# DLRM tower on one core: vector products in half-tile bursts, and row copies that stack two sample quarters on 128 partitions

### What is the reference?

```python
# B, F, D = 2048, 26, 128; 26 tables of 1000 to 125000 rows
e = jnp.stack([tbl_f[ids[:, f]] for f in range(26)], axis=1)     # (2048, 26, 128)
sd = jnp.einsum('bfd,bd->bf', e, dense)
ss = jnp.einsum('bfd,bgd->bfg', e, e)
iu, ju = jnp.triu_indices(26, k=1)
z = jnp.concatenate([dense, sd, ss[:, iu, ju]], axis=1)
h = jnp.concatenate([z, dense], axis=1)                          # (2048, 607)
h = jnp.maximum(h @ W_top1 + b_top1, 0.0)                        # 512
h = jnp.maximum(h @ W_top2 + b_top2, 0.0)                        # 256
y = h @ W_top3                                                   # (2048, 1)
```

### Which lines change?

The products of a half tile (64 samples) are done in one burst instead of two, at the places of the first and the third burst; the second and fourth places have none. In groups of two tiles the row copies put the quarters j = 0, 2 on partitions 0 to 63 and j = 1, 3 on partitions 64 to 127 (`stack` is 2), in two copies of half the elements each, so that a chunk of pairs is turned by two transposes of 128 x 117 instead of four of 64 x 117. In groups of one tile `stack` is 1, and the twelve transposes stay. The samples of a group now lie in the order j, k, q in `pairs_col` and `dense_col`, and layer 2 puts them back in the order k, j, q as it writes `h2`.

```diff
--- before.py
+++ after.py
@@ -126,6 +126,10 @@
     g_last = [g_first[g] + GROUPS[g] - 1 for g in range(len(GROUPS))]
     group_of = [g for g, w in enumerate(GROUPS) for _ in range(w)]
 
+
+    stack = [BLOCK // (3 - w) for w in GROUPS]
+    assert all(w in (1, 2) and GROUPS[g] * QUAD * stack[g] <= P for g, w in enumerate(GROUPS)) and BLOCK == 2
+
     BURSTS = 4
     AHEAD = 1
 
@@ -227,8 +231,8 @@
         picked = sb("picked", [P, 2, NH, WIDE])
         gram = sb("gram", [P, C * BLOCK * QUAD])
         pairs_row = sb("pairs_row", [P, J, PAIRS])
-        pairs_col = sb("pairs_col", [P, CH, BLOCK, J, QUAD])
-        dense_col = sb("dense_col", [P, 3, BLOCK, P])
+        pairs_col = sb("pairs_col", [P, CH, BLOCK * P])
+        dense_col = sb("dense_col", [P, 3, BLOCK * P])
         w1_dense = sb("w1_dense", [P, N1])
         w1_pairs = sb("w1_pairs", [P, CH, N1])
         w2_sb = sb("w2_sb", [P, M1, N2])
@@ -298,6 +302,15 @@
         def gram_of(g):
 
             return gram[:, 0:C * GROUPS[g] * QUAD].rearrange("p (f k q) -> p f k q", f=C, q=QUAD)
+
+        def dense_of(g):
+
+            return dense_col[:, g % 3, 0:GROUPS[g] * P].rearrange("p (j k q) -> p j k q", j=J, q=QUAD)
+
+        def pairs_row_of(g):
+
+            return pairs_row[:, :, :].rearrange("p j n -> p (j n)")[:, 0:J // stack[g] * PAIRS].rearrange(
+                "p (j n) -> p j n", n=PAIRS)
 
         def unit_ids(u):
 
@@ -453,20 +466,21 @@
             def products(t, i):
 
                 flat = vecs[:, t % X_SLOTS, :]
-                h, q0 = divmod(i * QUAD // BURSTS, QUAD // 2)
+                h, part = divmod(i, BURSTS // 2)
+                if part:
+                    return
                 if i == 0:
                     pe.wait_ge(turn_taken, group_at[t] + len(members[t]))
                     pe.wait_ge(picks_placed, t + 1)
-                if t >= 1 and q0 == 0:
+                if t >= 1:
                     pe.wait_ge(gram_taken, 2 * (t - 1) + h + 1)
-                for q in range(q0, q0 + QUAD // BURSTS):
+                for q in range(QUAD // 2):
                     for j in range(J):
                         s = QUAD * j + QUAD // 2 * h + q
                         mm = nc.tensor.matmul(gram_ps[h][QUAD * j:QUAD * j + C, q * C:(q + 1) * C],
                                               flat[:, s * V + 1:(s + 1) * V], flat[:, s * V:s * V + C],
                                               start=True, stop=True)
-                if q == QUAD // 2 - 1:
-                    mm.then_inc(gram_done, 1)
+                mm.then_inc(gram_done, 1)
 
             def rows(g, fill):
 
@@ -488,9 +502,10 @@
                     wait_taken(pe, use_at["rows", g, FILLS[-1]])
                     wait_taken(pe, use_at["rows", g, FILLS[-2]])
                 b = take_bank(use_at["pairs", g, c])
-                for j in range(J):
+                w *= stack[g]
+                for j in range(J // stack[g]):
                     mm = nc.tensor.transpose(mlp_ps[b][0:PC, j * w:(j + 1) * w],
-                                             pairs_row[0:w, j, c * PC:(c + 1) * PC], ident[0:w, 0:w])
+                                             pairs_row_of(g)[0:w, j, c * PC:(c + 1) * PC], ident[0:w, 0:w])
                 mm.then_inc(bank_full[b], 1)
 
             def layer1(g, m):
@@ -505,12 +520,12 @@
                     wait_taken(pe, use_at["pairs", g, CH - 2])
                 b = take_bank(use_at["layer1", g, m])
                 nc.tensor.matmul(mlp_ps[b][:, 0:n], w1_dense[:, m * P:(m + 1) * P],
-                                 dense_col[:, g % 3, 0:GROUPS[g], :].rearrange("p k s -> p (k s)"),
+                                 dense_col[:, g % 3, 0:n],
                                  start=True, stop=False)
                 for c in range(CH):
                     mm = nc.tensor.matmul(
                         mlp_ps[b][:, 0:n], w1_pairs[0:PC, c, m * P:(m + 1) * P],
-                        pairs_col[0:PC, c, 0:GROUPS[g], :, :].rearrange("p k j q -> p (k j q)"),
+                        pairs_col[0:PC, c, 0:n],
                         start=False, stop=(c == CH - 1))
                 mm.then_inc(bank_full[b], 1)
 
@@ -561,8 +576,10 @@
             eng.wait_ge(bank_full[b], number // 2 + 1)
             for k, f in enumerate(fill):
                 i, n = divmod(k, per)
-                src = mlp_ps[b][n * w:(n + 1) * w, i * P:(i + 1) * P].rearrange("p (j v) -> p j v", j=J)
-                op = copy(pairs_row[0:w, :, first_pair[f]:first_pair[f] + C - f], src[:, :, f:C])
+                src = mlp_ps[b][n * w:(n + 1) * w, i * P:(i + 1) * P].rearrange("p (j a v) -> p a j v", a=stack[g], v=QUAD)
+                for a in range(stack[g]):
+                    op = copy(pairs_row_of(g)[a * w:(a + 1) * w, :, first_pair[f]:first_pair[f] + C - f],
+                              src[:, a, :, f:C])
             op.then_inc(bank_taken[b], 1)
 
         @block.vector
@@ -613,12 +630,9 @@
 
             def pairs(g, c):
 
-                w = GROUPS[g]
+                n = GROUPS[g] * P
                 b = bank_ready(use_at["pairs", g, c])
-                nc.vector.tensor_copy(
-                    pairs_col[0:PC, c, 0:w, :, :].rearrange("p k j q -> p j k q"),
-                    mlp_ps[b][0:PC, 0:J * w * QUAD].rearrange("p (j k q) -> p j k q", j=J, q=QUAD),
-                ).then_inc(bank_taken[b], 1)
+                nc.vector.tensor_copy(pairs_col[0:PC, c, 0:n], mlp_ps[b][0:PC, 0:n]).then_inc(bank_taken[b], 1)
 
             def pick(t, s):
 
@@ -693,7 +707,8 @@
                     act.wait_ge(table_lo, last_in["vecs1"] + 1)
                 act.wait_ge(turned, group_at[t] + g + 1)
                 if g == 0:
-                    nc.scalar.copy(dense_col[:, g_of % 3, t - g_first[g_of], :], turn_ps[:, 0:P])
+                    nc.scalar.copy(dense_of(g_of)[:, :, t - g_first[g_of], :],
+                                   turn_ps[:, 0:P].rearrange("p (j q) -> p j q", q=QUAD))
                 for i, pos, n in runs(members[t][g]):
                     op = nc.scalar.copy(slot[:, :, pos:pos + n],
                                         turn_ps[:, i * P:(i + n) * P].rearrange("p (v s) -> p s v", v=n))
@@ -738,7 +753,8 @@
             def layer2(g, m):
                 n = GROUPS[g] * P
                 b = bank_ready(use_at["layer2", g, m])
-                nc.scalar.activation(h2[:, m, 0:n], mlp_ps[b][:, 0:n], ACT.Relu,
+                nc.scalar.activation(h2[:, m, 0:n].rearrange("p (k j q) -> p j k q", j=J, q=QUAD),
+                                     mlp_ps[b][:, 0:n].rearrange("p (j k q) -> p j k q", j=J, q=QUAD), ACT.Relu,
                                      bias=b2_sb[:, m:m + 1]).then_inc(bank_taken[b], 1)
 
             def layer3(g, _):
```

### Where does the old version spend its time?

The page is one execution under the profiler, slowest core; times in us unless marked ns, Lnnn a source line. Parts: engine busy times, 40 slices in busy tenths (PEclk is TensorE's granted clock), DMA queues, the critical chain, the costliest instruction groups (busy, mean ns, idle before and its releaser), DMA issues.

```text
span 412.9 us, 14002 instructions
## 1 busy us (share of the span) xinstructions
PE 368.3 (89%) x6241; PEld 336.2 (81%) x6241; DVE 228.1 (55%) x311; ACT 178.4 (43%) x512; POOL 271.1 (66%) x288
## 2 busy tenths in 40 slices
PE   0847867886999999999999999999999999988896
PEld 0846766785899989999899989998999989876786
DVE  3856765484736684658556774668466763221220
ACT  2316532344235453546253723454354625653332
POOL 5777777777777777777777777777777777500000
PEclk9995998798999999999999999999999999999669
DMA  7759944332333332432335233333253222100000
GB/s 192 186 138 240 265 106 117 79 85 65 81 89 80 84 80 71 110 86 71 81 90 106 71 81 84 86 82 91 67 104 88 72 53 61 46 3 2 2 2 1
DMA packets 24571, 36.08 MB, mean 87 GB/s; under 512 B 6908, under 2 KB 18300, under 8 KB 24512
## 3 DMA queue, kind: packets, MB, share of 16 engines
q1 hardware_dynamic: 15552, 16.82, 17.7%
q0 software_dynamic: 8960, 18.37, 17.2%
HBM read 35.16 MB, written 0.01 MB: 85 GB/s over the span
## 4 chain that ended last, share of the span: by engine, by line
PE 68%; POOL 19%; issue 6%; ACT 3%; DMA 2%; DVE 1%
POOL rows_in L407 19%; PE pick_ps L446 13%; PE pick_ps L448 12%; PE mlp_ps L511 10%; PE gram_ps L465 8%; PE turn_ps L429 7%; PE mlp_ps L522 7%; PE mlp_ps L507 4%; PE mlp_ps L492 3%; PE mlp_ps L480 3%; ACT pairs_row L565 2%; PE mlp_ps L533 2%; DMA rows_in<-tbl,ids_sb 1%; DMA ids_sb<-ids 1%; ACT vecs L698 1%
## 5 line engine op out<-in xcount | busy, mean ns | idle before, releaser
L407 POOL DMA_INDIRECT rows_in<-tbl,ids_sb x280 | 270.3, 965 | 86.9 <-issue 82.6
L593 DVE TENSOR_TENSOR hots<-id_rows,row_of 125x1024 fp32r<-125x1024 int32 (+1 forms) x149 | 172.6, 1173 | 110.7 <-PE pick_ps L448 106.2
L446 PE MATMUL pick_ps<-hots,tab_hi 125*128 125x256 f32 x570 | 168.6, 325 | 17.8 <-DVE hots L593 17.5
L448 PE MATMUL pick_ps<-hots,tab_lo 125*128 125x256 f32 x570 | 150.3, 292 | 0.0
L446 PEld LDWEIGHTS pick_ps<-hots,tab_hi 125*128 125x128 f32 x570 | 114.3, 201 | 20.8 <-issue 18.7
L448 PEld LDWEIGHTS pick_ps<-hots,tab_lo 125*128 125x128 f32 x570 | 114.7, 201 | 0.9
L698 ACT COPY vecs<-turn_ps 128x128 f32<-128x128 f32 (+3 forms) x154 | 64.3, 510 | 58.6 <-PE turn_ps L429 58.2
L429 PE MATMUL turn_ps<-ident,rows_in 128*128 128x128 f32 x296 | 51.8, 295 | 18.3 <-DMA rows_in<-tbl,ids_sb 13.2
L465 PEld LDWEIGHTS gram_ps<-vecs 128*26 128x26 f32 x4096 | 44.1, 104 | 12.0 <-issue 2.6
L465 PE MATMUL gram_ps<-vecs 128*26 128x26 f32 x4096 | 52.6, 192 | 1.4 <-ACT vecs L711 1.1
L429 PEld LDWEIGHTS turn_ps<-ident,rows_in 128*128 128x128 f32 x296 | 33.4, 146 | 22.1 <-DMA rows_in<-tbl,ids_sb 14.7
(11 more groups left out here) (34 smaller groups left out, 155.2 us busy)
## 6 DMA issues: line engine op xcount, KB each, us to landing
id_rows<-id_columns SPq DMA_DIRECT2D x31, 256.0 KB
rows_in<-tbl,ids_sb POOLq DMA_INDIRECT x280
vecs<-tbl SPq DMA_DIRECT2D x3, 448.0 KB
rows_in<-dense SPq DMA_DIRECT2D x16, 64.0 KB
id_rows<-id_columns SPq DMA_DIRECT2D x6, 128.0 KB
w_pairs<-W_top SPq DMA_DIRECT2D x3, 234.0 KB
w_pairs<-tbl SPq DMA_DIRECT2D x1, 560.0 KB
hidden<-tbl SPq DMA_DIRECT2D x1, 560.0 KB
```

Source lines behind the costliest of these rows:

```text
L407: nc.gpsimd.indirect_dma_start(rows_in[:, k % E_RING, i, :], None, tables[f], bass.IndirectOffsetOnAxis(ap=ids_sb[:, t * F + f:t * F + f + ...
L446: nc.tensor.matmul(out, tab_hi[0:KR, chunk_at[i] + c, :], hots[0:KR, a % HOT_RING, k, :], start=(c == 0), stop=False)
L448: mm = nc.tensor.matmul(out, tab_lo[0:KR, chunk_at[i] + c, :], hots[0:KR, a % HOT_RING, k, :], start=False, stop=(c == chunks[i] - 1))
L593: nc.vector.tensor_tensor(hots[0:KR, a % HOT_RING, 0:w, :], id_rows[0:KR, u % ID_RING, at:at + WIDE].unsqueeze(1).to_broadcast([KR, w, WIDE]),
```

### How long did it take before?

| what | value |
|---|---|
| time, median of 3 runs | 415.46 us (411.76 to 420.44) |
| the profiled execution's own time | 414.79 us |
| its span | 412.9 us |
| PE busy | 368.3 us, 89% |
| PEld (weight loads) busy | 336.2 us, 81% |
| DVE busy | 228.1 us, 55% |
| ACT busy | 178.4 us, 43% |
| POOL busy | 271.1 us, 66% |
| chain that ended last | PE 68%, POOL 19%, issue 6%, ACT 3%, DMA 2%, DVE 1% |

### What did the forecast say?

GpSimd's gathers and TensorE were taken to pace the kernel together. From 415.5 us, less 3.6 us of TensorE savings, plus 1.5 us for copies, less 0.5 us in the tail: about 413 us, range 407.5 to 418.5 us.

### Did it help?

The edit cost 2.2% of the run time.

The changed kernel took 423.68 us (median of 4 runs, 422.81 to 424.26) against 414.67 us for the kernel before: a ratio of 1.0215, 95% interval 1.0138 to 1.0292. It is slower, by about 9 us; the interval lies on both sides of the forecast's line of 2%.

What follows compares the result with a forecast made beforehand.

Steps and rivals of the forecast that it cites:

- the forecast's line of 2%: Whole kernel: chances given were faster by over 2% 0.14, within 2% 0.79, slower by over 2% 0.07.
- have idle time: Wide groups' row copies: ScalarE gets 2.2 us more per group, VectorE 1.3; near the loop's end 1 to 2 us lost.
- A merged burst saves an entry, 3 us in all: TensorE's products: 32 fewer bursts at 0.19 us idle before each are worth up to 6 us; 3 us taken.
- Moving the products has no price of its own: Products in the loop: the forecast's sum has no term for their new places.
- Six full transposes instead of twelve half ones save 5.0 us: TensorE's pair transposes in seven wide groups: 84 become 42, at 0.12 us each, saving 5.0 us.
- The gathers cap the gain at 3.6 us: Loop's end: last turn 8.4 us after last gather starts, awaited gather lands in 4.79 us; only 3.6 us can count.
- ScalarE falls behind, turns are late, the clock falls in the gaps: 425 us: Loop's turns: ScalarE's added 2.2 us per group makes TensorE wait and its clock fall, 425 us; slower by over 2%: 0.07.
- 204 to 205 ns almost whatever their size: Row copies: cost nearly independent of size; with half the elements estimated at 0.17 us each.

### Why was the prediction wrong?

The forecast was 413 us (407.5 to 418.5 us), no change beyond 2%. The changed kernel took 423.7 us against 414.7 us before. It merges the four bursts of products of a tile into two, and it doubles the row copies of wide groups (into partitions 0 to 63 and 64 to 127) to halve their pair transposes.

**The main cause** is that ScalarE's doubled row copies are on TensorE's path. With the second copy of each pair left out in all groups but the first, everything else as changed, the time was 0.992 of before; with all copies it was 1.022. That is 3.0% of the time, 12 us, and it outweighs what the fewer transposes save. With four short bursts the same step was from 0.985 to 1.005, 2.0%. (Both steps also leave out VectorE's second copies, but in the changed kernel TensorE waited for a row copy of VectorE only once, for 0.3 us.) The second cause is the merge of the bursts: alone in the old kernel it made the time 1.018 of before, on top of the stacked copies it took it from 1.005 to 1.022, and without the second copies from 0.985 to 0.992.

Point by point:

1. *Both ScalarE and VectorE "have idle time" for the added copies, so these cost only 1 to 2 us.* This step failed, and it decided the outcome. The forecast had the amount about right, 2.2 us more per wide group on ScalarE: its row copies went from 29.5 to 46.6 us, 2.4 us per wide group. But a share of busy time of 43% says nothing on the moment when one copy is awaited. ScalarE works its list in order, and TensorE waits for it at two points: at layer 3, which needs the bank that the row copies empty, and at turns, which need the bank that the copies into `vecs` empty. The first fill's copies grew from 1.94 to 3.25 us, by 1.3 us, where layer 3 had come 1.2 us after their end. In the changed kernel, in which it also comes sooner, layer 3 waited for them for 6.1 us in all; moving it one place later brought the time from 423.7 to 418.3 us (1.022 to 1.011 of before). Turns waited 4.6 us for ScalarE, as before. Only with the stacking alone, the bursts as before, did they wait 12.5 us.

2. *A merged burst saves an entry, 3 us in all.* This failed in its sign. The entries did go: 14.5 us became 7.6 us over tiles 4 to 14. But a burst of 64 records took 0.62 us on average and one of 128 took 1.59 us, not 1.24 us, with a typical longest gap of 0.29 us between two records. That ate all of it (27.4 us became 34.9 us). The forecast priced the entry and took the inside of a burst as proportional to its length. The gaps have no releaser in the profile. They fit a reading in which instructions of some 8 ns each are executed faster than they are supplied, and the stock runs out late in a burst; that is not shown. In the old kernel, 64 and 64 records with other work between them took 0.60 us each, and the kernel took 415.1 us, as before. The Trainium skill's page "Advanced Engine Details and Errata", section "Engine Queue Depths", gives TensorE a queue of 64 instructions, noted there as complicated with tiling; that such a queue exists agrees with gaps that come late in a burst, its depth no run here shows.

3. *Moving the products has no price of its own.* The forecast put this at nothing and never asked what stood behind them. In the old kernel a burst of 0.66 us stood between the rows and layer 3 and covered ScalarE's copies. With short bursts near the new places the old kernel kept its time (ratio 1.002), since its copies were over anyway, 0.4 us before layer 3; with the stacked copies the same move took it from 1.005 to 1.025. The move alone cost 0.2%, the stacking alone 0.5%, both together 2.5%.

4. *Six full transposes instead of twelve half ones save 5.0 us.* Right in kind, but the forecast had half the size. The pair transposes, their entries and the entries into the picks right behind them fell from 13.1 to 5.3 us for five groups, 1.6 us per wide group, 10.9 us for seven. The forecast took the 0.12 us of a transpose within a run of them. The runs are as many as before, but getting into one fell from 0.32 to 0.12 us and getting out of it from 0.25 to 0.11 us, the same each time within 5 ns: the half transposes work on 64 partitions, the full ones and the picks beside them on 125 to 128. The kernel with four bursts and the second copies left out, at 0.985 of before, shows that this gain is real, though part of the 1.5% is that its row copies have half the elements of the old ones.

5. *The gathers cap the gain at 3.6 us.* A cap exists, but the change never reached it. In the changed kernel the last turn came 18.9 us after the last gather had started. In the fastest kernel measured (four bursts, second copies left out, 407.5 us) TensorE waited for gathers at the end of the loop, once for 3.3 us, and the last turn came 2.8 us after the last gather, not 4.8 us. So work saved could move the last turn forward by about 8.4 - 2.8 = 5.6 us.

6. *ScalarE falls behind, turns are late, the clock falls in the gaps: 425 us.* This was named as the strongest way to the other side, with a chance of 7% for slower. The number is near what happened, and ScalarE was late, but it was layer 3 that waited and not the turns, and the clock cost little. The granted clock fell twice in the loop of the changed kernel, 3.4 us at 1.2 GHz each, about 2 us after TensorE had waited for ScalarE; in the old kernel it stayed at 2.4 GHz from 102 to 385 us. 6.8 us at half speed lose 3.4 us at most.

On the cost of a small copy: the forecast read "204 to 205 ns almost whatever their size" from two means that mix shapes. In the kernel before, one of ScalarE's copies of 64 partitions took 243 ns with 104 elements and 168 ns with 12; in the changed kernel it took 199 ns with 52 elements. Halving the elements saved 44 ns of 243 ns, and the first fill's 16 copies took 3.25 us where 8 had taken 1.94 us. The Trainium skill's page "ScalarE: Activation LUTs", section "What ACT_TABLE_LOAD costs", gives an ACTIVATE with immediate scale and bias 186 ns plus 0.833 ns per element; the copies of this trace, which read PSUM, agree on the slope, 0.85 ns (44 ns for 52 elements), and show a smaller fixed part, about 155 ns.

What stays open: of the 12 us that the second copies cost, 7 us are seen in TensorE's waits for ScalarE ahead of layer 3, layer 2, the rows and the turns (13.9 us in the changed kernel, 6.8 us without the second copies); the rest was not found. The old kernel with merged bursts lost 7.5 us by its ratio. In its profiled execution tiles 4 to 14 took 5.0 us more than before, of which 2.2 us are in the products and most of the rest in two gaps without a releaser, of 1.8 and 1.0 us. Each of the four kernels with merged bursts had one such gap of 1.5 to 2.1 us near 160 us which the kernels with short bursts did not have. The cause of these gaps, and of those inside the long bursts, wasn't found.

### What carries over to other kernels?

An engine that is 43% busy can still be the one that is waited for. Before doubling its instructions, find in the timeline each point where the critical engine needs something that stands behind them in the other engine's list, and read how much slack there is: here it was 1.2 us, the copies grew by 1.3 us, and the moved burst took away another 0.8 us. Moving a piece of work also removes the cover that it gave to what stood behind it.

Here some 155 ns of a copy's 205 ns are a fixed price, and splitting each copy in two made ScalarE's row copies of the wide groups 1.75 times as dear (23.0 to 40.2 us, summed). Count instructions before elements, and put that count on the engine that pays it.

Very small matmuls in a long row are worth less than their spacing promises. Look for gaps without a releaser inside a burst before making it longer. Short bursts between larger pieces avoided the loss in the old kernel (415.1 us against 423.6 us), but not in the changed one (424.1 us against 423.7 us), where what the burst had covered mattered more.

### What was unexpected of the hardware?

TensorE ran the weight loads of small matmuls 8 ns apart (128 of them in 1.06 us at best). But in the loop of the changed kernel 21 of 22 bursts of 128 stopped, at the longest for about 0.3 us, mostly between the 100th and 124th record. In the other kernels with merged bursts the longest stop came anywhere from the 67th to the 127th record. Bursts of 64 stopped less often and for less, in the kernel before for 0.24 us at most, between the 42nd and 63rd record. The last three bursts of the changed kernel, each a few microseconds after a wait of TensorE, had no such stop; late bursts of two other kernels with merged bursts did, so a wait beforehand is not shown to prevent it.

From the start of a pick's weight load to that of a pair transpose behind it, TensorE took 0.32 us when the transpose had 64 partitions and 0.12 us when it had 128, in each of the 15 entries of tiles 4 to 14.
